# Spacing of 25 node chunks over the edge groups of a fused GNN, mixing and expert layer: four chunks per five groups in place of one per group

## The edit

Only the list FIN changes. It gets one more lower bound: chunk c is not finished before group 39 + ceil(5 c / 4). The number of groups and of steps stays, as does the work of each chunk.

```diff
+FIRST = -(-(FOLD + 10) // TS)
 FIN = []
 for c in range(NC):
-    FIN.append(max(DONE[c] + 1, FIN[-1] + 1 if c else -(-(FOLD + 10) // TS)))
+    FIN.append(max(DONE[c] + 1, FIN[-1] + 1 if c else 0, FIRST - (-5 * c // 4)))
 MIX = [TS * g - 3 for g in FIN]
 STEPS = FIN[-1] + 3
```

## The program it belongs to

```python
xn = _layernorm(x, axis=-1)                       # x: 6250 nodes x 256
# graph part: 106250 edges, sorted by dst
m = xn[src] @ weights[:256] + edge_attr @ weights[256:]
norm = where(deg > 0, rsqrt(max(deg, 1)), 0)      # deg: edges that end at a node
h = segment_sum(m * norm[dst][:, None], dst, 6250) + h_bias
# mixing part: linear attention, 8 heads of 32
q, k, v = split((xn @ w_qkv + b_qkv) by head)
kv = einsum('bhnd,bhne->bhde', _ln(k), _ln(v)) / 6250
ret = einsum('bhnd,bhde->bhne', q, kv) + xn
mix = gelu(ret @ w1 + b1) @ w2 + b2 + xn
x = x + h + mix
# expert part: 2 of 8 experts, chosen from the mean of all normalised rows
y = sum over the two chosen of w_e * (gelu(z @ W1[e] + b1[e]) @ W2[e] + b2[e]),  z = _layernorm(x)
x = x + layernorm(y + z) * gamma + beta
```

## Where the time went without the edit

| what | value |
|---|---|
| time, median of three | 1684.41 us |
| profiled execution: time | 1679.08 us |
| profiled execution: span | 1677.3 us |
| TensorE matmul busy | 1223.8 us (73%) |
| GpSimd busy | 932.5 us (56%) |
| VectorE busy | 639.0 us (38%) |
| ScalarE busy | 502.8 us (30%) |
| last one-hot of a group starts at | 1298.2 us |
| last row root (the 25th chunk) starts at | 1344.2 us |

### Its profile

The page is one execution under the profiler, slowest core; times in us unless marked ns, Lnnn a source line. Parts: engine busy times, 40 slices in busy tenths (PEclk is TensorE's granted clock), DMA queues, the critical chain, the costliest instruction groups (busy, mean ns, idle before and its releaser), DMA issues.

```text
span 1677.3 us, 23389 instructions
## 1 busy us (share of the span) xinstructions
PE 1223.8 (73%) x7816; PEld 884.6 (53%) x7816; DVE 639.0 (38%) x1643; ACT 502.8 (30%) x976; POOL 932.5 (56%) x1005
## 2 busy tenths in 40 slices
PE   0147677676767777666787787878566849999997
PEld 0023333333433343334665566666334649999997
DVE  6112323333233232223343343342222246666665
ACT  6311111111111111112322232331111247666674
POOL 5566666666766666666655566566665003334342
PEclk9988888788978978777777777887877759999999
DMA  9856665666656666566767577666665143000001
GB/s 275 280 157 191 196 199 175 193 196 191 204 177 196 194 193 189 173 215 209 215 212 221 182 230 223 216 224 219 190 215 171 34 147 87 24 19 24 24 19 31
DMA packets 202034, 282.25 MB, mean 168 GB/s; under 512 B 20140, under 2 KB 172946, under 8 KB 200687
## 3 DMA queue, kind: packets, MB, share of 16 engines
q1 hardware_dynamic: 149299, 159.25, 31.2%
q0 software_dynamic: 39888, 108.97, 20.8%
q10 hardware_dynamic: 12750, 12.80, 2.4%
HBM read 255.35 MB, written 25.60 MB: 168 GB/s over the span
## 4 chain that ended last, share of the span: by engine, by line
PE 39%; another core or an unknown queue 23%; issue 16%; DVE 7%; ACT 6%; DMA 6%; SPq 2%; DVEq 1%; POOL 1%; ACTq 0%; POOLq 0%
PE bank L1074 8%; PE bank L1085 8%; PE bank L852 5%; DMA xch<-x 4%; PE bank L838 3%; PE bank L938 2%; PE bank L948 2%; PE bank L846 2%; PE bank L911 2%; PE bank L905 1%; PE bank L979 1%; PE bank L977 1%; ACT fl L604 1%; PE bank L913 1%
## 5 line engine op out<-in xcount | busy, mean ns | idle before, releaser
L542 POOL DMA_INDIRECT ring<-xn_table,src_sb x831 | 801.2, 964 | 454.5 <-issue 228.7
L838 PE MATMUL bank<-ring,s 128*32 128x512 f32 x1662 | 255.0, 680 | 56.3 <-DMA ring<-xn_table,src_sb 46.2
L852 PE MATMUL bank<-fl_t,wg 128*128 128x128 f32 x1120 | 185.6, 329 | 46.8 <-ACT fl_t L604 32.9
L846 PE MATMUL bank<-ident,fl 128*128 128x128 f32 x280 | 58.2, 343 | 193.5 <-ACT fl L604 162.4
L852 PEld LDWEIGHTS bank<-fl_t,wg 128*128 128x128 f32 x1120 | 170.9, 238 | 52.6 <-ACT fl_t L604 34.9
L846 PEld LDWEIGHTS bank<-ident,fl 128*128 128x128 f32 x280 | 37.1, 169 | 265.8 <-ACT fl L604 207.1
L1204 DVE TENSOR_TENSOR acc<-acc,bank 128x96 f32 x277 | 70.6, 255 | 204.2 <-issue 74.6
L1209 DVE TENSOR_TENSOR xt_lo<-bank,xt_hi 128x250 fp32r<-128x250 f32 (+1 forms) x75 | 37.9, 505 | 256.1 <-ACT xt_hi L604 140.0
L604 ACT ACTIVATE xt_hi<-bank 128x250 fp32r<-128x250 f32 (+1 forms) x75 | 33.4, 446 | 301.2 <-remote 191.2
L1074 PE MATMUL bank<-xf_hi,fw_hi 128*128 128x256 f32 x400 | 113.9, 285 | 8.0 <-DVE fw_lo L1518 6.0
L593 POOL TENSOR_TENSOR rx<-vex,half 125x2 f32<-125x2 f32 x25 | 17.7, 707 | 182.3 <-DVE nmx L1492 182.3
(11 more groups left out here) (215 smaller groups left out, 2455.2 us busy)
## 6 DMA issues: line engine op xcount, KB each, us to landing
ring<-edges SPq DMA_DIRECT2D x207, 512.0 KB
ring<-xn_table,src_sb POOLq DMA_INDIRECT x831
xnr<-xn_table SPq DMA_DIRECT2D x50, 125.0 KB
xnr<-xn_table SPq DMA_DIRECT2D x25, 250.0 KB
xch<-x SPq DMA_DIRECT2D x25, 250.0 KB
base_rows<-xch ACTq DMA_DIRECT2D x25, 250.0 KB
x_rows<-xnr ACTq DMA_DIRECT2D x25, 250.0 KB
out<-res SPq DMA_DIRECT2D x25, 250.0 KB
```

What stands on the lines that cost most here:

```text
L542: pool.indirect_dma_start(out=to, out_offset=None, in_=table, in_offset=bass.IndirectOffsetOnAxis(ap=index, axis=0),).then_inc(done, 16)
L838: mm = pe.matmul(ps_seg[t % 2][j * W:(j + 1) * W, :], lhsT=s32[:, t % 3, j * TS + i, :].bitcast(F32), rhs=ring[:, u, j, :], start=i == 0, ...
L846: mm = pe.transpose(ps_t[:, c * P:(c + 1) * P], fl[:, c * P:(c + 1) * P], ident[:, :])
L852: mm = pe.matmul(ps_y[:, o * P:(o + 1) * P], lhsT=wg[:, c, o * P:(o + 1) * P], rhs=fl_t[:, c, :], start=c == 0, stop=c == 3)
```

## On the chip

Slower: a run takes 0.54% more time than it did.

The changed kernel is slightly slower: 1689.0 us median against 1681.79 us, 42 runs each. The ratio is 1.0054, 95% interval 1.0037 to 1.0072, about 9 us. It is taken over the executions in the faster of two states, all 42 of the changed kernel and 36 of the kernel before (median 1679.8 us), so it is larger than the ratio of the two medians. The profiled execution has a span of 1690.5 us against 1677.3.

A forecast was written before the change was run, and what follows sets the result against it. Edge groups without a chunk were taken as bound by gathers, those with one by TensorE and its waits. From 1684 us, 11 us for short groups and 2 us for earlier row loads were subtracted: 1671 us, range 1653 to 1690.

The forecast's parts named there:

- the price of a group without a chunk, 14.6 us: Edge stage: a group without a chunk lets TensorE catch up, taking 10.6 us plus 4 us of other waits.
- the late groups: Late edge stretch: twelve groups at 17.6 us before, counted after the change in the even mix at 18.2 us each.
- What bounds the stage: Edge stage: groups without a chunk go by gathers, TensorE idle a third; groups with one by TensorE with its waits.
- Five groups at 18.2 us each: Edge stage: four groups at 19.05 us and one at 14.6 make 90.8 us; 581 us in all, 11 us less.
- this almost linear pace: Edge stage, counterargument: pace is almost linear in chunks per group, which would give no gain.
- The number of chunks: Edge stage after the change: 32 groups, four in five of them with a chunk.
- The earlier load of a chunk's rows: Load of a chunk's rows, held until an earlier chunk's mean, is let go a group earlier: 2 us less.
- The other side: Edge stage, slower case: 26 groups at 19.05 us, 6 at 16.9, 597 us plus some at the end; about 1695 us.

## Afterwards

### Why the prediction missed

I forecast 1671 us, a gain of 13 us: 11 us because groups without a chunk would be short, 2 us because a chunk's rows would be loaded earlier. The kernel became about 9 us slower (ratio 1.0054, 1.0037 to 1.0072).

**The main cause of the slowdown is the last edge group.** The groups of edges are numbered from 0 to 69. The change moved chunk 22 from group 66 to 67, and with it the chunk's mean from group 68 to group 69, the last, and its row root (a square root on ScalarE) to just ahead of a copy that TensorE waits for there. From its first to its last one-hot sum (the matmuls that sum a group's edges by destination) the last group took 8.0 us before and 14.5 us after: 1.9 us for the mean's small matmuls, 1.5 us for a ScalarE table load of 1.28 us and the root in front of the copy, and 3.1 us because TensorE ran at a granted clock of 0.77 and not 1.00. The Trainium skill puts such a load at about 1283 ns and a switch of tables at about 2.66 us with its drain (ScalarE: Activation LUTs, What ACT_TABLE_LOAD costs). The trace agrees on the load, but the root began at once after it, so the measured 1.5 us stand.

In the last group GpSimd has issued its last gather, and TensorE waits for none behind which this work could hide. With the change kept and only chunks 21 and 22 put one group earlier, the last group took 8.1 us and the ratio fell to 1.0009 (0.9975 to 1.0042). With no group left out and three chunks moved to groups 66 to 68, the kernel was slower as well, 1.0041 (1.0010 to 1.0073), with 14.4 us for the last group. Six kernels have all the work and differ only in where the chunks stand. In the three whose last group holds no mean it took 8.0 to 8.1 us, and 29.5 to 32.7 us together with the steps after it. In the three whose last group holds one it took 11.4, 14.4 and 14.5 us, and 38.7 to 41.4 us together. The timed ratios fall in the same two sets: 1.0009 and 1.0016 for the two other kernels with a short end, 1.0041, 1.0054 and 1.0074 for the three with a long one. Single intervals touch, the order is the same in all. What stays uncertain is the clock's part: one of the last groups with a mean ran at the full clock, and its end was 39.0 us long all the same.

**The step of the prediction that failed is the price of a group without a chunk, 14.6 us, set beside 19.05 us for a group with one,** and with it the late groups at 18.2 us each. Groups 38 to 68 took 579.4 us before and 581.5 after, where I had forecast 11 us less for the stage. The two prices do not hold together. Five groups at 19.05 us and seven at 14.6 make 16.5 us on average, and the late stretch of the kernel before, which has that mix, measured 17.6 us. The changed kernel took 16.8 and 19.3 us in their place, and the sum did not move.

Point by point:

- **What bounds the stage.** I said that groups without a chunk go by the gathers and groups with one by TensorE and its waits. The first half held: with half of the gathers left out, groups without a chunk fell from 16.8 to 11.6 us. The second half is not shown. Those with one fell too, from 19.3 to 17.4 us, and in that run TensorE waited 78.6 us for loads of chunk rows, against 11.0 in the changed kernel.
- **Five groups at 18.2 us each.** For the groups that all had a chunk before this was near in size: groups 38 to 57 took 371.9 us, 18.6 us each, where they had taken 388.9. The gain of 17 us is what the step from 19.05 to 18.2 us gives for 20 groups, but it comes with four chunks fewer in the stretch.
- **The late groups.** I let them rise from 17.6 to 18.2 us, 7 us in twelve. They rose from 190.5 to 209.6 us, 17.3 to 19.1 us each, 19 us in eleven. So four chunks left the first stretch and took 17 us with them, and brought 19 us to the second. The pace goes by the number of chunks and no effect of their spacing can be seen: in six schedules, with 13 to 20 chunks in the first stretch, the 31 groups together took 576 to 588 us, and two traces of the same code differ by 12 us in the first 20 groups alone. Timed, the two kernels with spread chunks and a short end gained nothing (0.9975 is the lower end of both intervals, and the forecast was 0.992). I had named this almost linear pace as what works against the gain, and priced the late groups as if it did not hold.
- **A group without a chunk at 14.6 us.** On average it took 16.8 us in the changed kernel, and 14.1 us in the late groups of the kernel before, where those with a chunk took 21.2 to 24.1. So a group without one was already short before the change where it followed a long one, and the sum of the two is what counts.
- **The number of chunks.** I counted four in five of 32 groups, 25.6. Both lists mix 24 chunks in groups 38 to 69, so the forecast's own prices would have given 18 us less and not 11.
- **The earlier load of a chunk's rows.** The wait of the load queue for the mean, 41.5 us in 300, went away as forecast. The 2 us put down for it cannot be seen in the stage: 579.4 us before, 581.5 after.
- **The other side.** I put the slower case down to late groups at full pace, groups without a chunk at 16.9 us, and some microseconds at the end of the edges, 1695 us in all. This is close to what happened. Its prices were near (19.1 and 16.8 us measured); with 24 chunks in place of its 26 they give 592 us, the same as before, so all of the loss is left to the end of the edges. To that end I gave no size. The group into which the last chunks' work slides can be read off the two lists, and with the prices of the mean's matmuls and of the table load it would have given the 3.4 us of work, if not the clock.

Why a chunk costs what it does, wherever it stands, stays open. Two thirds of its mixing matmuls left out gave 0.9956 (0.9925 to 0.9988), 7 us for 25 chunks. Most of its transfers left out gave 0.9911 (0.9873 to 0.9948), 15 us. With fewer matmuls the granted clock of whole executions was also lower (0.830 against 0.846) and TensorE waited 17.7 us in place of 5.1 for chunk rows from 760 to 1160 us, so the matmuls' own share may be more than the 7 us. Both left out together, and the waits between engines that take their work in order, were not tried.

### What to carry to other kernels

Spreading side work over a loop that is bound by something else pays only if the added work costs more than in proportion where it is dense; compare the pace at three densities first, and apply the same slope to the stretch that receives the work. Try the prices that you assume on a stretch of the kernel before: if they miss its time, they will miss the change. Then look at where the last piece of the moved work lands: here the last iteration of the main stream covered nothing, and a few microseconds there outweighed what the middle showed. Two stretches of equal code differed by 12 us between traces, so a gain below that has to be timed, not read from one profile.

### What the hardware showed that I had not expected

- Leaving out half of the gathers of the changed kernel left it 311 us below the kernel before: 17.5 us per group of keys and values fell to 11.5, with TensorE then busy 94% at a granted clock of 1.00, against 0.85 in the kernel before (its window from 160 to 660 us).
- With two thirds of the mixing matmuls left out, a stretch of 400 us held 284 matmuls fewer and only 10 us less of TensorE's busy time (306.8 against 317.0 us), at a granted clock of 0.78 against 0.79. Over whole executions the granted clock was 0.821 to 0.845 in ten of that kernel and 0.835 to 0.857 in 29 of the kernel before.
- In the last group, with nothing else running on GpSimd, the same 16 matmuls of the projection took 2.00 us in one trace and 3.72 us in another, at a granted clock of 1.00 and 0.77 over the group; in the slower one the clock was 1.00 up to the end of the mean's matmuls and 0.51 in the 6.1 us after them.
